# Last stage of a transformer kernel: LayerNorm's normalisation of a unit's four tiles split between ScalarE and VectorE

**Profile.** One profiled execution on the slowest core, in us unless ns is written; L12 is line 12 of the kernel. 1 busy time (PEld: TensorE's weight loads), 2 busy tenths in 40 slices (PEclk: granted clock), 3 DMA queues, 4 the chain that ended last, 5 costly groups with the idle time before them and its releaser, 6 DMA issues. The chain is left out here.

```text
span 1044.4 us, 25706 instructions
## 1 busy us (share of the span) xinstructions
PE 875.2 (84%) x9415; PEld 624.3 (60%) x9415; DVE 802.2 (77%) x2328; ACT 571.8 (55%) x912; POOL 563.3 (54%) x614
## 2 busy tenths in 40 slices
PE   6837999856787876999999357999999999878987
PEld 1215777634555553666666236888888888745555
DVE  7786999977777753988888455788888775379995
ACT  2465888443444433666666422667666665355654
POOL 4300577567777773555555576556565730046664
PEclk9967999888999988999999656999999999989999
DMA  8644555141232354544443311124241410023332
GB/s 251 249 145 118 155 165 164 56 176 66 71 81 75 81 154 95 145 155 151 158 151 123 108 46 53 42 79 142 80 141 59 124 52 15 29 76 100 108 104 52
DMA packets 86909, 114.74 MB, mean 110 GB/s; under 512 B 36384, under 2 KB 55520, under 8 KB 86016
## 3 DMA queue, kind: packets, MB, share of 16 engines
q1 hardware_dynamic: 75856, 94.99, 30.9%
q0 software_dynamic: 8192, 16.79, 5.5%
q10 hardware_dynamic: 2736, 1.31, 0.5%
HBM read 73.73 MB, written 35.13 MB: 104 GB/s over the span
## 5 line engine op out<-in xcount | busy, mean ns | idle before, releaser
L1128 POOL TENSOR_TENSOR moe_h_lo<-moe_hid,moe_h_hi 128x512 f16<-128x512 f32 x78 | 90.3, 1159 | 91.9 <-ACT moe_h_hi L1285 87.3
L1833 ACT ACTIVATE split_table<-attn_psT 128x1024 f32<-128x1024 f32 x64 | 65.3, 1020 | 95.9 <-PE attn_psT L1711 85.6
L1391 DVE SCALAR_TENSOR_TENSOR moe_hid<-moe_psU,split_to_hidden,moe_act_g 128x512 f32<-128x512 f32 x110 | 80.5, 745 | 24.3 <-ACT moe_act_g L1279 24.2
L1279 ACT ACTIVATE moe_act_g<-moe_psG,split_unscale 128x512 f32<-128x512 f32 x110 | 75.7, 688 | 39.3 <-PE moe_psU L1210 35.1
L1285 ACT ACTIVATE moe_h_hi<-moe_hid 128x512 f16<-128x512 f32 x110 | 68.6, 624 | 33.1 <-DVE moe_hid L1391 33.1
L1900 DVE TENSOR_REDUCE split_table<-attn_psN 128x16 f32<-128x1024 f32 x62 | 75.2, 1213 | 13.2 <-PE attn_psN L1686 13.1
L1122 POOL DMA_INDIRECT scratch_xs<-cell_xn,res_row x64 | 63.9, 998 | 25.8 <-issue 19.1
L1628 POOL DMA_INDIRECT cell_h<-scratch_ys,res_slot x64 | 62.5, 977 | 19.6 <-issue 19.6
L1122 POOL DMA_INDIRECT scratch_xs<-moe_xn,res_row x64 | 62.1, 970 | 19.5 <-issue 19.5
L1723 PE MATMUL attn_psO<-heads_vheads,split_table 128*64 128x18 f32 x2048 | 72.1, 213 | 0.1
L1628 POOL DMA_INDIRECT cell_y<-scratch_ys,res_slot x64 | 62.5, 976 | 17.7 <-issue 17.4
(11 more groups left out here) (348 smaller groups left out, 2786.8 us busy)
## 6 DMA issues: line engine op xcount, KB each, us to landing
early_ctxT<-in_keys SPq DMA_DIRECT2D x16, 512.0 KB, 3.6
scratch_ys<-cell_h SPq DMA_DIRECT2D x26, 256.0 KB, 2.0
early_ctxT<-in_values SPq DMA_DIRECT2D x8, 544.0 KB, 4.0
mlstm_vals<-in_values SPq DMA_DIRECT2D x8, 544.0 KB, 3.7
scratch_fw<-ffn_table SPq DMA_DIRECT2D x8, 544.0 KB, 4.5
res_x<-in_x SPq DMA_DIRECT2D x16, 256.0 KB, 6.2
early_ctxT<-in_ctxT SPq DMA_DIRECT2D x16, 256.0 KB, 6.2
attn_in_ctxT<-attn_in_ctxT SPq DMA_DIRECT2D x64, 64.0 KB
```

Source lines behind the costliest of these rows:

```text
L1128: pool.tensor_tensor(h_lo[u % 3][c][:, :], hid[u % 2][c][:, :], h_hi[u % 3][c][:, :], ALU.subtract).then_inc(lo_done[c], 1)
L1279: act.activation(act_g[c][:, :], psG[c][:, :], ACT.Silu, scale=sw.unscale[:, 0:1]).then_inc(silu_done, 1)
L1391: v.scalar_tensor_tensor(out=hid[u % 2][c][:, :], in0=psU[c][:, :], scalar=sw.to_hidden[:, 0:1], in1=act_g[c][:, :], op0=ALU.mult, op1=ALU ...
L1833: act.activation(probT[i % 2][:, :, :, :, :].rearrange("p r b m q -> p (r b m q)"), psT[:, :], ACT.Exp).then_inc(prob_done, 1)
```

**Timings so far.**

- time, median of 3 (lowest to highest): 1043.82 us (1041.63 to 1046.98)
- profiled execution's own time, span: 1046.22 us, 1044.4 us
- busy over the span: TensorE, VectorE, ScalarE, GpSimd: 84%, 77%, 55%, 54%
- the last stage: about 913 us to the end
- its steady part, 924 to 1008 us (84 us): TensorE, VectorE, ScalarE, GpSimd busy: 73.3, 79.5, 47.4, 54.5 us
- granted TensorE clock in that part: 1.00

**Reference program.**

```python
x = x + _L1_ffn_ref(_layernorm(x, axis=-1), L1_ffn_w1, L1_ffn_w3, L1_ffn_w2)

def _layernorm(x, axis=-1, eps=1e-05):
    m = jnp.mean(x, axis=axis, keepdims=True)
    v = jnp.var(x, axis=axis, keepdims=True)
    return (x - m) / jnp.sqrt(v + eps)

# _L1_ffn_ref: 8 experts (E), 256 tokens of each batch per expert (C), D = 128, F = 352
    gate = jnp.einsum('becd,edf->becf', x, w1)
    up = jnp.einsum('becd,edf->becf', x, w3)
    h = jax.nn.silu(gate) * up
    out = jnp.einsum('becf,efd->becd', h, w2)
```

**Patch.** From unit 2 on, ScalarE writes the first two tiles of xn as Identity(x * rstd + start), placed behind gate(p,1) and ahead of high_part(p,0), and VectorE writes the other two as before. GpSimd forms start = -mean * rstd in `begin`, with two operations on 128x4 values beside the two of `root`. TensorE's turn waits for both engines.

```diff
-    SLOTS = 6
+    SLOTS, ON_ACT = 6, 2
...
+        if p >= 4:
+            v.wait_ge(self.minus_done, ONE + p - 3)
+            v.wait_ge(self.xn_more, ONE + p - 3)
         self.ln.statistics(v, p, p % 2, self.x[q])
 
-    def normalise(self, eng, p):
+    def begin(self, pool, p):
+
+        k = p % 2
+        pool.wait_ge(self.ln.var_done, ONE + p + 1)
+        if p >= 4:
+            pool.wait_ge(self.xn_more, ONE + p - 3)
+        pool.tensor_scalar(self.minus[k][:, :], self.ln.mv[k][:, :, 0], -1.0, None, ALU.mult).then_inc(self.minus_done, 1)
+        self.ln.root(pool, p, k)
+        pool.wait_ge(self.minus_done, ONE + p - 1)
+        pool.wait_ge(self.ln.rstd_done, ONE + p + 1)
+        pool.tensor_tensor(self.start[k][:, :], self.minus[k][:, :], self.ln.rstd[k][:, :], ALU.mult).then_inc(self.start_done, 1)
+
+    def normalise(self, v, p):
         if p:
-            eng.wait_ge(self.turned, ONE + p)
-        self.ln.apply(eng, p, p % 2, self.x[p % self.SLOTS], self.xn).then_inc(self.xn_done, 1)
+            v.wait_ge(self.turned, ONE + p)
+        v.wait_ge(self.ln.rstd_done, ONE + p + 1)
+        x, k = self.x[p % self.SLOTS], p % 2
+        for t in range(self.ON_ACT if p >= 2 else 0, TILES):
+            ins = v.tensor_scalar(self.xn[:, t, :], x[:, t, :], self.ln.mv[k][:, t, 0:1], self.ln.rstd[k][:, t:t + 1],
+                                  ALU.subtract, ALU.mult)
+        ins.then_inc(self.xn_done, 1)
+
+    def normalise_more(self, act, p):
+
+        act.wait_ge(self.turned, ONE + p)
+        act.wait_ge(self.start_done, ONE + p - 1)
+        x, k = self.x[p % self.SLOTS], p % 2
+        for t in range(self.ON_ACT):
+            ins = act.activation(self.xn[:, t, :], x[:, t, :], ACT.Identity, bias=self.start[k][:, t:t + 1],
+                                 scale=self.ln.rstd[k][:, t:t + 1])
+        ins.then_inc(self.xn_more, 1)
...
@@ phase_ffn, gpsimd
-                    ln.root(pool, p + 2, p % 2)
+                    early.begin(pool, p + 2)
...
@@ phase_ffn, tensor, turn(p)
                 pe.wait_ge(early.xn_done, ONE + p + 1)
+                if p >= 2:
+                    pe.wait_ge(early.xn_more, ONE + p - 1)
...
@@ phase_ffn, scalar
                 gate(p, 1)
+                if p + 2 < UNITS:
+                    early.normalise_more(act, p + 2)
                 high_part(p, 0)
```

More of the change, by code:

```diff
@@ L2024, in __init__ @@
         self.ln = LayerNorm(r)
+        self.minus, self.start = [r.sb(f"minus{k}", [P, TILES]) for k in range(2)], [r.sb(f"start{k}", [P, TILES]) for k in range(2)]
+        self.minus_done, self.start_done, self.xn_more = r.sem("minus"), r.sem("start"), r.sem("xn_more")
         self.w_in, self.x_in = [r.sem(f"w_in{w}") for w in range(3)], [r.sem(f"x_in{q}") for q in range(self.SLOTS)]
```

**After the run.** The edit saved 1.3% of the run time.

The changed kernel takes 1029.92 us (median of 4, 1027.88 to 1031.31) against 1045.03 us before (median of 4: the the three whose median was 1043.82 us, and one more); the ratio is 0.9866, 95% interval 0.983 to 0.9901. Nearly all of it can be read in the last stage. From the transposes of unit 1 to those of unit 15 the kernel before took 1023.87 - 916.37 = 107.50 us, the changed one 1005.57 - 912.46 = 93.11 us, which is 14.4 us less.

A forecast was written before the change was run, and what follows sets the result against it. The wait chain through VectorE's normalise set the 7.47 us unit; after the change TensorE would bound it. Unit 2's 1.38 us plus 13 turns of 0.80 us give 11.8 us, less some tenths: 1032.5 us, range 1029.5 to 1037.5.

The forecast's parts named there:

- The bound after: Last stage: the loop through VectorE falls to about 6.1 us, below TensorE's own 6.67 us, so TensorE becomes the bound.
- The gap: TensorE's wait for the normalised tiles before the transposes, 0.80 us per unit; 13 turns gain it, 10.4 us.
- What leaves the path: Two of the four tiles leave VectorE's normalise in each unit of the last stage, about 1.38 of 2.75 us.
- In unit 2: First unit to gain in the last stage; as down is absent there, it may keep the whole 1.38 us.
- The other side: Later low parts push GpSimd's begin and low_part(p-1,2) past down's start, 0.8 us or more per unit; time ends at 1045 us.
- The sum: Last stage: 1.38 us from unit 2 plus 10.4 us from 13 turns, 11.8 us together, less some tenths.
- ScalarE's price: ScalarE takes two added operations of 0.48 us per unit, delaying the two high parts behind them by some 0.8 us.
- table load: On ScalarE, one between Silu and Identity would break the forecast; elsewhere Identity and Exp alternate behind a single load.

**Why the prediction was right, and what it mis-sized.**

**The main cause.** Before, TensorE's transposes waited 0.96 us in every unit for VectorE's normalise, which took 2.75 us. The change cut normalise to 0.59 us, that wait is gone, and a unit takes 6.46 us instead of 7.47 us. Two things in the change shorten normalise: VectorE has half of the operations, and GpSimd's low parts (its share of the split of the hidden values into f16 parts) start later, as the high parts of ScalarE on which they wait are held back by ScalarE's two new operations. Halving VectorE's work alone (ScalarE's two operations placed so that GpSimd's low parts start as early as before) left 1.39 us of normalise and a unit of 6.46 us, 1030.76 us in all: this is enough by itself. The later start of GpSimd's low parts alone (VectorE kept all four operations, ScalarE's two went to a spare tile) left 1.95 us and a unit of 6.68 us, 1032.30 us in all: most of the gain, 0.79 of 1.01 us, but not all, as the fourth operation still ran into a low part. Where the low parts were held back further, by a swap of two operations on ScalarE in the kernel before, all four operations took 1.11 us and a unit again 6.46 us, 1029.64 us in all, with no work moved.

**The bound after: right.** The prediction said that the loop through VectorE, from one normalise to the next, falls to 6.1 us, below TensorE's own work, and that only TensorE's gap is gained. TensorE's busy share in the steady part went from 87% to 99%. With the work halved and the low parts early, as the prediction pictured it, that loop is 6.46 - 0.39 = 6.07 us, as normalise ends 0.45 us before the transposes and would need only 0.06; in the changed kernel it is about 5.3 us. Of the 6.46 us that are left, about 0.1 us is still a wait of down for GpSimd's low part.

**The gap: mis-sized, and this is most of the miss.** The prediction took the 0.80 us of idle time that the timeline notes before the transposes, and a unit of 6.67 us after. Measured were 7.47 - 6.46 = 1.01 us. The idle time is counted from the modelled end of the last matmul, 0.22 us behind its start, while matmuls of down start 0.055 us apart in a full queue. In the kernel before the last one started at 948.19 and the transposes at 949.20, 1.01 us later; now they follow at 0.05 us. That gives 1.01 - 0.05 = 0.96 us, and the four transposes take 0.61 instead of 0.66 us when they follow directly. Over the 12 steady units the gain is 12 x (7.467 - 6.461) = 12.1 us, against 12 x 0.80 = 9.6 us forecast for them.

**What leaves the path: right in direction, wrong in kind.** The prediction counted 2.75 / 4 = 0.69 us for each operation and so 1.38 us for two. No operation takes 0.69 us. It takes 0.34 us free of GpSimd and up to 1.18 us when it starts just behind a low part, since it then ends only after that low part; in the kernel before, two of four did so. That two operations fewer made normalise 1.36 us shorter where the low parts stayed early (2.75 to 1.39 us) agrees with the 1.38 us by luck: what went was one slow operation and one quick one. The Trainium skill, page "SBUF — State Buffer", section "🔬 SBUF: two separate sides", says of the ports that VectorE and GpSimd share that an instruction in one of VectorE's two-port modes and one of GpSimd exclude each other for the whole of the one that starts first: it calls this "an exclusive lock, not a bandwidth split". The trace agrees for VectorE behind GpSimd: the operation begun at 953.87 ended 0.08 us behind the low part that had begun at 953.77. It does not show as much the other way round: a low part that started 0.13 us behind a VectorE operation took 1.21 us instead of 1.15, though that operation ran on for 0.20 us. That normalise runs in a two-port mode, and that these ports are what is shared here, no run shows. In the changed kernel normalise became 2.16 us shorter; in the steady units the error cost nothing, as TensorE is the bound either way. In unit 2, where no down precedes, the gain was 10.41 - 8.01 = 2.40 us and not 1.38: normalise fell from 2.73 to 0.59 us there, which is 2.14. The other 0.26 us lie ahead of it; a likely source, not tested, is that after the transposes of unit 1 TensorE still ran at the lower granted clock of 0.5 for 6.0 us before and for 5.5 us after.

**The other side happened in one unit only, and its mechanism was near.** The fear was that the two added GpSimd operations and the later low parts would delay down by 0.8 us or more per unit. In one unit they did: the transposes of unit 3 came 7.57 us behind those of unit 2 (7.48 us before), as the low part that down needs started at 924.80, behind the bias, though its high part had ended at 923.66. This took 1.1 us over a steady unit, once. From there on GpSimd kept up, though its wait of 0.52 us ahead of that low part is filled and no longer noted. With one more operation of 0.22 us on GpSimd, ahead of the bias, a unit took 0.05 us more.

**The sum.** Forecast were 11.8 us in the stage, less some tenths; measured were 2.40 (unit 2) - 0.09 (unit 3) + 12.1 (the other twelve) = 14.4 us there. The measured 1029.92 us lies only 0.4 us above the lower end of the range, 1029.5 us: the time came out within the range by little, and the terms of the sum were too small by 2.6 us together. The two profiled executions differ by 18.3 us; 3.9 us of that lie ahead of the stage, whose first transposes began at 913.3 us before and 909.4 us after (908.2 to 913.3 us in the six traces), before any changed code runs.

**ScalarE's price: right.** The prediction took 0.48 us for one of its operations and some 0.8 us of delay for the high parts; one took 0.482 us, as in the earlier stage, two of them 0.87 us overlapped. The Trainium skill, page "ScalarE: Activation LUTs", section "What ACT_TABLE_LOAD costs", gives 186 ns + 0.833 N ns and about 93 ns for each pointer operand, by which an estimate for N = 128 with scale and bias comes to 479 ns; the trace agrees with its 482 ns. No table load appeared between Silu and Identity: the one of this stage stands ahead of its first Silu, in both kernels. ScalarE's tiles were ready 0.5 us before VectorE's (945.65 against 946.17) and not more than 1 us, which cost nothing.

**What to carry to other kernels.**

Before work is moved away from VectorE because an operation looks slow, read what GpSimd runs at that moment. If a 0.34 us operation shows 1.1 us beside a GpSimd instruction, first try to reorder the engine that releases that instruction: here a swap of two lines on ScalarE brought 1029.64 us, against 1029.92 us for the split over three engines, and the same 6.46 us per unit. Look at the end of the loop as well: in the traces the last unit took 2.9 us more with the swap than with the split, from its transposes to the end, as the later low parts had nothing left to hide behind. And size the gap of a pipelined engine by the distance between the starts of its instructions, not by the idle time noted after a modelled end.

**What the runs showed of the hardware that was not expected.**

The delay of a VectorE operation beside GpSimd depends on which of the two starts first, within about a quarter of a microsecond. In the kernel with all four operations on VectorE, the one on 128x128 f32 that started 0.16 us ahead of the low part, at 949.17, took 0.34 us; the one started 0.10 us behind it, at 949.43, took 1.18 us. The other way round, GpSimd behind VectorE, the loss was 0.06 us (a low part begun at 955.06 in the kernel before).

In the same kernels VectorE's operations with an operand in PSUM (0.75 us for 128x512) took the same with and without a low part beside them, and so did the operations on the same 128x128 tiles that form the statistics (0.27 to 0.29 us); the loss fell on normalise alone.
